# Waits that put the first transfers of an attention and feed-forward kernel in an order

## The diff under test

The loads of `w_qkv` wait until x tile 2 has landed. x tiles 4 and 5 wait for weight piece 3, tiles 6 and 7 for piece 4, tiles 8 to 10, the bias and the first store of `xnT` for piece 5. The transposes of tiles 4 to 7 move from the groups 4, 7, 10, 13 of `FIRST` to 17, 19, 21, 23, and their `rstd` with them. The statistics of tiles 8 to 10, the normalising of tiles 8 and 9 and their `rstd` move from before step 0 into it. The store's semaphore is split in two by parity, and ScalarE computes one Ln on a constant before its first `rstd`.

```diff
 # TensorE
         for n, g in enumerate(FIRST):
             dense(g)
-            if n in (4, 7, 10, 13):
-                turn_xn_tile(4 + (n - 4) // 3)
+            if n in (17, 19, 21, 23):
+                turn_xn_tile(4 + (n - 17) // 2)
 # ScalarE
         E.wait_ge(d_c, 32)
+        E.activation(A["mv"][:, 7:8], A["cf"][:, 18:19], AF.Ln, bias=A["cf"][:, 16:17]).then_inc(a_w, 1)
         rstd(0)
+        E.wait_ge(a_w, 1)
         rstd(1)
...
             evacuate(g)
-            if n in (0, 2, 5, 8, 11, 14):
-                rstd(4 + (n + 1) // 3)
+            if n in (15, 17, 19, 21):
+                rstd(4 + (n - 15) // 2)
...
-                if n == 1 and i + 10 < NT:
+                if n == 1 and 0 < i and i + 10 < NT:
                     rstd(i + 10)
                 evacuate(g)
+            if i == 0:
+                rstd(8)
             take_weights(i)
+            if i == 0:
+                rstd(9)
+                rstd(10)
 # VectorE
-                E.wait_ge(d_xs, 16 * (s - 1))
+                E.wait_ge(d_xs[s % 2], 16 * (s // 2))
...
-        for t in range(4, 10):
+        for t in range(4, 8):
             statistics(t)
             normalise(t)
-            if 5 <= t <= 8:
+            if t > 4:
                 take_xn(t - 1)
-        statistics(10)
+        take_xn(7)
         E.wait_ge(d_c, 32)
-        E.wait_ge(d_bo, 16)
         for i in range(NA):
             compact(i)
...
             spread(i)
+            if i == 0:
+                statistics(8)
+                normalise(8)
+                statistics(9)
+                normalise(9)
+                statistics(10)
...
+            if i == 2:
+                E.wait_ge(d_bo, 16)
 # SyncE
         for t in range(4):
             load_x(t)
-        for t in range(1, NT):
-            if t == 5:
-                E.dma_start(A["bo"][:], bout_d).then_inc(d_bo, 16)
+        for t in range(4, 8):
+            if t % 2 == 0:
+                E.wait_ge(d_w[3 + (t - 4) // 2], 16)
+            load_x(t)
+        def store_xn(s):
+            E.wait_ge(v_xt, 4 * s + 4)
+            E.dma_start(xn_sc[s, :, :].rearrange("p (k c) -> p k c", k=8),
+                        xnT[:, :, 512 * (s % 2): 512 * (s % 2) + 512]).then_inc(
+                d_xs[s % 2], 16)
+
+        E.wait_ge(d_w[5], 16)
+        for t in range(8, 11):
+            load_x(t)
+        E.dma_start(A["bo"][:], bout_d).then_inc(d_bo, 16)
+        store_xn(0)
+        for t in range(8, NT):
             if t + 3 < NT:
                 E.wait_ge(v_xn, t + 1)
                 load_x(t + 3)
-            if t % 4 == 0 and t > 0:
-                s = t // 4 - 1
-                E.wait_ge(v_xt, t)
-                E.dma_start(xn_sc[s, :, :].rearrange("p (k c) -> p k c", k=8),
-                            xnT[:, :, 512 * (s % 2): 512 * (s % 2) + 512]).then_inc(d_xs, 16)
+            if t % 4 == 0:
+                store_xn(t // 4 - 1)
 # GpSimd
+        E.wait_ge(d_x0[2], 16)
         for n in range(6):
             E.dma_start(wq3[:, :, 512 * n: 512 * (n + 1)], src[:, :, 512 * n: 512 * (n + 1)]).then_inc(d_w[n], 16)
```

More of the change, by code:

```diff
@@ L215, in sem @@
         return stack.enter_context(nc.semaphore("s_" + name))
-    d_c, d_bo, d_wo, d_xs, d_fa, d_fb, d_cf, d_cp = (
-        sem("d_" + n) for n in ("c", "bo", "wo", "xs", "fa", "fb", "cf", "cp"))
+    d_c, d_bo, d_wo, d_fa, d_fb, d_cf, d_cp = (
+        sem("d_" + n) for n in ("c", "bo", "wo", "fa", "fb", "cf", "cp"))
     d_x0 = [sem("d_x0%d" % n) for n in range(8)]
@@ L222, in build_program @@
     d_x = [sem("d_x%d" % n) for n in range(3)]
+    d_xs = [sem("d_xs%d" % n) for n in range(2)]
     d_st = [sem("d_st%d" % n) for n in range(2)]
@@ L230, in build_program @@
     p_d, p_s, p_t, p_o, p_y = (sem("p_" + n) for n in ("d", "s", "t", "o", "y"))
-    a_d, a_e, a_ln, a_rs, a_pt, a_ot, a_g = (
-        sem("a_" + n) for n in ("d", "e", "ln", "rs", "pt", "ot", "g"))
+    a_w, a_d, a_e, a_ln, a_rs, a_pt, a_ot, a_g = (
+        sem("a_" + n) for n in ("w", "d", "e", "ln", "rs", "pt", "ot", "g"))
     v_me, v_d, v_va, v_xn, v_xt, v_sm, v_cd, v_pw, v_dup, v_h, v_ac, v_ot = (
@@ L706, in sync_engine @@
                 load_x(t + 3)
-            if t % 4 == 0 and t > 0:
-                s = t // 4 - 1
-                E.wait_ge(v_xt, t)
-                E.dma_start(xn_sc[s, :, :].rearrange("p (k c) -> p k c", k=8),
-                            xnT[:, :, 512 * (s % 2): 512 * (s % 2) + 512]).then_inc(d_xs, 16)
+            if t % 4 == 0:
+                store_xn(t // 4 - 1)
             if t >= 11:
                 store_st(t - 11)
-        E.wait_ge(v_xt, NT)
-        E.dma_start(xn_sc[NS - 1, :, :].rearrange("p (k c) -> p k c", k=8),
-                    xnT[:, :, 512: 1024]).then_inc(d_xs, 16)
+        store_xn(NS - 1)
         def load_xn(s):
@@ L730, in store_out @@
                 d_o[tt % 3], 16)
-        E.wait_ge(d_xs, 16 * NS)
+        E.wait_ge(d_xs[0], 16 * (NS // 2))
+        E.wait_ge(d_xs[1], 16 * (NS // 2))
         load_xn(0)
```

## What the kernel has to compute

```python
xn = _layernorm(x, axis=-1)                    # x: (8, 4096, 1024) f32
# attention: windows of 4 rows, stride 2, 8 heads of 128
qkv = xn @ w_qkv                               # w_qkv: (1024, 3072)
win = qkv[:, idx]                              # idx: 4 rows from each even row
dots = einsum('bnqhd,bnkhd->bnhqk', q, k) * C ** (-0.5)
o = einsum('bnhqk,bnkhd->bnqhd', softmax(dots), v)
s = zeros.at[:, idx].add(o @ w_out + b_out)    # overlapping windows are added up
# feed-forward, 4096 wide, then 5 spike steps that depend on y alone
h = square(relu(xn @ W_fc.T))
y = h @ W_proj.T
g = silu(spikes(y) / 5)
return x + s * g
```

## Baseline

| what | value |
|---|---|
| time, median of 3 runs | 1466.4 us |
| the profiled execution: time | 1464.88 us |
| the profiled execution: span of the slowest core | 1463.2 us |
| TensorE matmul busy | 1412.4 us, 97% of the span |
| VectorE, ScalarE, GpSimd busy | 647.5, 393.3, 32.3 us |
| chain that ended last | PE 94%, DMA 3% (`wq<-w_qkv`), VectorE 1% |
| granted TensorE clock, mean | 0.993 of full speed |

### Its profile

The page is one execution under the profiler, slowest core; times in us unless marked ns, Lnnn a source line. Parts: engine busy times, 40 slices in busy tenths (PEclk is TensorE's granted clock), DMA queues, the critical chain, the costliest instruction groups (busy, mean ns, idle before and its releaser), DMA issues.

```text
span 1463.2 us, 20428 instructions; the slowest of 8 cores (1461.0 to 1463.2 us)
## 1 busy us (share of the span) xinstructions
PE 1412.4 (97%) x7274; PEld 670.2 (46%) x7274; DVE 647.5 (44%) x1168; ACT 393.3 (27%) x658; POOL 32.3 (2%) x47
## 2 busy tenths in 40 slices
PE   4699999999999999999999999999999999999997
PEld 2244545554555455444444444444444444444443
DVE  4324555455544335246246246245245245245245
ACT  3234333333333333311301311301301301311310
POOL 1000000000000010000000000000000000000000
PEclk9899999999999999999999999999999999999999
DMA  9966545534442636613013113113104104103102
GB/s 201 223 105 118 120 101 86 117 80 104 86 87 61 130 77 194 195 54 98 23 38 107 29 32 106 37 27 110 37 23 114 36 18 120 37 16 93 37 15 86
DMA packets 51137, 123.58 MB, mean 84 GB/s; under 512 B 3680, under 2 KB 18144, under 8 KB 50016
## 3 DMA queue, kind: packets, MB, share of 16 engines
q1 hardware_dynamic: 32944, 84.54, 19.4%
q0 software_dynamic: 18096, 37.75, 16.2%
HBM read 113.89 MB, written 46.14 MB: 109 GB/s over the span
## 4 chain that ended last, share of the span: by engine, by line
PE 94%; DMA 3%; another core or an unknown queue 1%; DVE 1%; issue 0%; ACT 0%; POOL 0%; DVEq 0%; ACTq 0%; POOLq 0%
PE pD L286 30%; PE pO L390 15%; PE pS L390 15%; PE pD L268 14%; PE pD L277 8%; PE pD L295 8%; DMA wq<-w_qkv 3%; PE pS L322 1%; PE pS L319 1%; PE pT L333 1%; PE pO L344 1%; PE pT L307 1%; DVE acc L656 0%; POOL wq L759 0%
## 5 line engine op out<-in xcount | busy, mean ns | idle before, releaser
L413 ACT ACTIVATE hrl<-pD 128x512 bf16<-128x512 f32 x256 | 152.8, 597 | 349.1 <-PE pD L286 341.5
L604 DVE TENSOR_TENSOR hsb<-hrl 128x512 bf16<-128x512 bf16 x256 | 108.3, 425 | 297.1 <-ACT hrl L413 296.9
L268 PE MATMUL pD<-xnT,wq 128*128 128x512 bf16 x1024 | 229.4, 382 | 5.0 <-DMA wq<-w_qkv 3.7
L286 PE MATMUL pD<-xnc,fcA 128*128 128x512 bf16 x1024 | 223.1, 379 | 0.0
L286 PE MATMUL pD<-xnc,fcB 128*128 128x512 bf16 x1024 | 222.3, 379 | 0.0
L268 PEld LDWEIGHTS pD<-xnT,wq 128*128 128x128 bf16 x1024 | 100.5, 98 | 127.4 <-issue 10.3
L286 PEld LDWEIGHTS pD<-xnc,fcB 128*128 128x128 bf16 x1024 | 100.4, 98 | 120.7
L286 PEld LDWEIGHTS pD<-xnc,fcA 128*128 128x128 bf16 x1024 | 99.8, 98 | 119.8
L277 PE MATMUL pD<-wq,xnT 128*128 128x512 bf16 x528 | 122.5, 387 | 10.4 <-DMA wq<-w_qkv 10.4
L488 ACT ACTIVATE gsb<-acc 128x1024 bf16<-128x1024 bf16 x32 | 33.8, 1055 | 336.6 <-DVE acc L656 336.6
L597 DVE SCALAR_TENSOR_TENSOR stt<-bo,pD 128x512 bf16<-128x512 f32 x60 | 41.2, 687 | 169.4 <-PE pD L295 169.4
(11 more groups left out here) (62 smaller groups left out, 869.4 us busy)
## 6 DMA issues: line engine op xcount, KB each, us to landing
xi<-x SPq DMA_DIRECT2D x32, 512.0 KB, 6.3
out<-xi SPq DMA_DIRECT2D x32, 512.0 KB, 3.9
xt<-x SPq DMA_DIRECT2D x24, 512.0 KB, 4.9
xn_sc<-xnT SPq DMA_DIRECT2D x8, 1024.0 KB, 5.1
st_sc<-stt SPq DMA_DIRECT2D x32, 256.0 KB, 2.4
wpr_sc<-w_projT POOLq DMA_DIRECT2D x16, 512.0 KB, 6.9
xnc<-xn_sc SPq DMA_DIRECT2D x8, 1024.0 KB, 9.7
sti<-st_sc SPq DMA_DIRECT2D x32, 256.0 KB, 6.6
```

The source lines that it names most:

```text
L268: mm = E.matmul(bank[:], A["wq"][:, base: base + 128], xnT[:, kc, c0: c0 + 512], start=(kc == 0), stop=(kc == 7))
L286: mm = E.matmul(bank[:], A["fcA" if part < 16 else "fcB"][:, w0: w0 + 128], A["xnc"][:, x0: x0 + 512], start=(kc == 0), stop=(kc == 7))
L413: E.activation(dst, pD[n % 3][:], AF.Relu if kind == "fc" else AF.Copy).then_inc(a_d, 1)
L604: E.tensor_tensor(A["hsb"][:, c0: c0 + 512], hr, hr, ALU.mult).then_inc(v_h, 1)
```

## Measured

New time over old: 0.9964, so close to no change.

The changed kernel takes 1461.09 us (median) against 1466.49 us before. The ratio is 0.9964, with a 95% interval of 0.9951 to 0.9978: faster by 5.3 us, clear of noise and within 2%. Some executions, of every kernel here, had cores of one die at a lower clock and took longer; ratios, the times compared (1460.18 to 1461.79 us for the changed kernel) and medians of cores leave those executions or cores out.

What follows compares the result with a forecast made beforehand. TensorE-bound (97% busy) except early waits for weight pieces: piece 5 at 64.5 us, v groups 14.21 us and four transposes start step 0 at 80.5 instead of 88.4, 8 us sooner, less 1 to 2: 1459 us, between 1452 and 1465.

Steps and rivals of the forecast that it cites:

- The forecast of 1459 us, 7 us faster, within 1452 to 1465: Whole kernel: net gain about 7 us, to 1459 us; chance 0.98 of staying within 2%, 0.01 of faster by more.
- whatever moves piece 5 moves the end: After the last weight piece lands, TensorE runs in fixed order without long waits, so its landing sets the end.
- Piece 5 at about 64.5 us instead of 74.2: Start of kernel: the last attention weight piece lands at about 64.5 us, after five pieces and x tiles 4 to 7.
- The weights were to start at 9 us: Weight loads start once x tile 2 lands, estimated at 9 us; piece 0 lands about 11.2 us later, at 20.
- A piece was to take 7.4 us: Weight queue: each 1 MB piece takes about 7.4 us of all DMA engines.
- the traffic put behind piece 5 was counted as 10 us: DMA: three x tiles, the bias and the 1 MB store move behind piece 5, about 6 tiles' worth, 10 us.
- 1.8 us for the four transposes (x tiles 4 to 7) moved behind piece 5: TensorE, behind piece 5: four moved transposes cost some 0.45 us each of the 0.61 recorded.
- 1 to 2 us given back in steps 0 and 1: Step 0 loses 1 to 2 us to `rstd(8)` and to work on tiles 8 to 10 squeezed between softmax work.
- The clock: TensorE behind piece 5: the last seven v groups take 14.21 us, as in the kernel before.
- The strongest way to the other side: VectorE and ScalarE wait for x tiles 8 to 10; TensorE stands over 8 us, giving 1470 us; no separate chance.

## Review

### Why the prediction was right, and which terms were off

The main cause of the measured 5.3 us: less of the x queue's traffic stood ahead of the last attention weight piece, piece 5, so that it landed 10.8 us sooner (73.2 to 62.4 us, median of cores), and 5.4 us of the lead were given back up to the second attention step. SyncE's waits, which put x tiles 4 to 10, the bias and the first store behind weight pieces, are what the gain rests on: with them alone taken out again piece 5 came at 68.9 us, and the kernel took 1.0003 of the time before (0.9992 to 1.0013). The 4.3 us between 68.9 and 73.2 go by the traffic to x tiles 11 and 12 and part of a second store, which the new order of the engines issues later; no run shows this by itself.

**The forecast of 1459 us, 7 us faster, within 1452 to 1465**, held: 1461.09 us. The direction, and the argument that whatever moves piece 5 moves the end, were right. Behind the transpose of tile 9 nothing of the lead was lost: the slowest cores were 3.9 us apart there, and 3.9 us apart at the end. That the forecast came so near is in part luck: two errors in the landing of piece 5, 5.4 us one way and 4.5 us the other, nearly cancelled, as follows.

**Piece 5 at about 64.5 us instead of 74.2.** Measured: 62.4 instead of 73.2, and 64.65 in the core of the profile. The forecast added up piece 0 at 20 us, five pieces at 7.4 us and four x tiles at 1.7 us, which is 63.8 and not 64.5.
- The weights were to start at 9 us, once x tile 2 had landed, and piece 0 to land 11.2 us later, at 20. In the slowest core tile 2 landed at 12.3 us, the issue started at 12.96 us, the first weight packets came at 16.5 us, and piece 0 landed at 25.45 us, 12.5 us after its issue. That is 5.4 us too late. The error was to price the landing of tile 2 by its share of the traffic. What the wait for tile 2 costs was not asked either: meanwhile the DMA engines stood quite empty for 1.6 to 3.5 us, by core. With that wait taken out, piece 5 came 4.0 us sooner, and the kernel took 0.9925 of the time before (0.9901 to 0.9949) instead of 0.9964.
- A piece was to take 7.4 us. From piece 0 to piece 5 the changed kernel took 64.65 - 25.45 = 39.2 us, with four x tiles at 1.7 between, so 6.5 us a piece: 4.5 us too early over five pieces.
- Outside this sum, the traffic put behind piece 5 was counted as 10 us, from the lines that the diff moves. Tiles 11 and 12 and part of a second store had also been ahead of it, and they too moved back, because their issue hangs on tiles 8 and 9 being normalised and on the transposes of tiles 4 to 7. SyncE's queue had moved 9.07 MB by 74 us before, and 7.46 MB with the new engine order and no waits for weights.

Before the change, the weights were issued at 1.59 us and the x tiles at 1.94 us, and between 10 and 20 us each of the two queues moved 1.11 MB (core 3): a queue issued first is not served alone. The Trainium skill, in "DMA: Bandwidth & Descriptors", section "Queues, rings and completion order", says that each DMA engine takes turns between the queues that have work for it. The trace agrees with that.

**1.8 us for the four transposes (x tiles 4 to 7) moved behind piece 5** held: the last three stand 3.90 us apart in the changed kernel, where the 16 matmuls between them take 3.45. Before, they had been done ahead of piece 5, where TensorE waited for weights anyway.

**1 to 2 us given back in steps 0 and 1** is the term that failed. Measured: 3.6 us, which is the 5.4 given back less 1.8 for the transposes (some 0.5 ahead of the transpose of tile 8, where the wait grew from 1.31 to 1.97 us, and 3.1 between tiles 8 and 9: 14.0 us before, 17.1 after). The prediction had named the work on VectorE and ScalarE and that it is squeezed into two steps, but its price came from no count of waits. Most of the cost came one step later. `rstd(8)` stood behind all six evacuations of step 0 (ScalarE copying a group's sums out of a bank), so VectorE waited 4.9 us to normalise tile 8, was late with tiles 9 and 10 and with the softmax of step 1, and got to tile 11's statistics at 105 us. ScalarE, in strict order, stood 3.45 us for them with full banks behind it, and TensorE waited for a bank. With `rstd(11)` alone moved to the end of step 1, that wait vanished from every core, and the kernel took 1459.04 and 1459.29 us. With `rstd(8)` moved forward too, the kernel took 1457.5 us, 0.9945 of the time before (0.9931 to 0.9959), and piece 5 to tile 9 took 43.8 us instead of 46.7.

**The clock.** TensorE stands 6.97 us ahead of piece 5, and the next 8 matmuls take 3.57 us, 0.45 us each at a granted clock of 0.50 of full speed, the 1.2 GHz level, instead of 0.22. The prediction took this over from the kernel before (14.21 us for 56 matmuls), and it was much the same again. In step 1 the clock also fell in six cores of the changed kernel; it cost nothing there, since with a full clock the bank wait was 2.65 instead of 1.25 us.

**The strongest way to the other side**, TensorE standing for the softmax of steps 0 and 1 by more than 8 us, did happen in kind but not in size, 3.6 us. x tiles 8 to 10 were no part of it: behind 78 us VectorE waits for no load in any core.

Not tried: no wait for tile 2 together with the two `rstd` moves, neither that wait nor SyncE's waits, each of the deferred transfers alone, and the store's split semaphore alone. The early Ln brought nothing: without the wait for tile 2 the first group of matmuls starts at 23.8 us, and before the change at 23.7.

### What to carry to other kernels

When transfers share full engines, add up what stands ahead of the one that the compute engine waits for, and include the transfers that are paced by what the change delays. A wait for a landing ahead of the important queue is not free when nothing else fills the engines: it costs the time until the first new packet, here 4.0 us at the landing that mattered, and more in the slowest core, which sets the time. When work is moved into a steady pipeline, follow the in-order engines for two steps: an early wait in one step can surface as a bank wait in the next.

### What the runs showed of the hardware

- With GpSimd's issue released by the landing of x tile 2 and at most the rest of tile 3 in flight, the first packets of a load that converts f32 to bf16 came 1.7 to 1.8 us after the start of the issue in four cores of the changed kernel and 2.8 to 3.5 us after it in the other four (core 1: 12.96 and 16.5 us). The Trainium skill, in "DMA: Bandwidth & Descriptors", section "Latency and other measured facts", gives about 1 us to the first byte of a software queue, the kind that GpSimd issues on here. This trace shows 1.7 to 3.5 times that, and the measurement decides.
- x tiles 0 to 3 are issued within 2 us. With nothing beside them tile 0 landed at 7.9 us, and with weights beside it, before the change, at 7.2 us (medians of cores); but tile 2 landed at 10.3 to 12.3 us, against 14.1 to 15.1 in the six cores of the kernel before in which VectorE waited for it. Being alone brought the group forward, and not its first member.
